# First projection two tiles ahead in the first layer; the eight-head layer's norm sums made by an accumulating DMA and scaled one product later

**Profile.** The page is one execution under the profiler, slowest core; times in us unless marked ns, Lnnn a source line. Parts: engine busy times, 40 slices in busy tenths (PEclk is TensorE's granted clock), DMA queues, the critical chain, the costliest instruction groups (busy, mean ns, idle before and its releaser), DMA issues.

```text
span 2402.2 us, 42488 instructions
## 1 busy us (share of the span) xinstructions
PE 2335.2 (97%) x18193; PEld 1478.7 (62%) x18193; DVE 1818.6 (76%) x2246; ACT 773.8 (32%) x1879; POOL 170.9 (7%) x202
## 2 busy tenths in 40 slices
PE   8998999999999999999999999999999999999998
PEld 6665699999999984433333333333333444587786
DVE  6888488889899989799999999999999611122323
ACT  4666511222223332013333312333322311233333
POOL 0000000000000000000000000123210210000000
PEclk9999999999999999999999999999999999999999
DMA  8999400111110113203444434455644642111221
GB/s 257 314 318 288 133 33 19 36 37 32 41 32 33 49 57 92 95 30 79 94 96 99 90 85 95 112 124 128 146 116 85 224 143 83 53 53 53 71 87 61
DMA packets 157630, 244.72 MB, mean 102 GB/s; under 512 B 84944, under 2 KB 87432, under 8 KB 157059
## 3 DMA queue, kind: packets, MB, share of 16 engines
q1 hardware_dynamic: 118819, 151.30, 21.1%
q0 software_dynamic: 12800, 64.76, 12.3%
q10 hardware_dynamic: 25824, 25.96, 3.4%
HBM read 131.65 MB, written 48.13 MB: 75 GB/s over the span
## 4 chain that ended last, share of the span: by engine, by line
PE 37%; DVE 13%; DMA 3%; issue 2%; ACT 1%; POOL 0%; SPq 0%; ACTq 0%; POOLq 0%; DVEq 0%; PEldq 0%
PE a_acc L1434 17%; DVE a_wgt L1334 11%; PE a_acc L1489 9%; PE a_acc L1476 4%; PE a_pz L1489 3%; PE a_pz L1459 3%; DMA a_w_nb<-a_wgt 2%; DVE a_turned L1314 1%; ACT a_wgt L1561 1%; DMA a_rho_b<-rho 1%; PE a_acc L1428 0%; POOL a_rstd L1508 0%; PE a_acc L1449 0%; DMA shared<-x 0%; DMA l_zres<-z 0%
## 5 line engine op out<-in xcount | busy, mean ns | idle before, releaser
L1434 PE MATMUL a_acc<-a_wgt,hbuf 128*32 128x416 f32 x9384 | 834.2, 515 | 18.1 <-DVE a_wgt L1334 17.8
L1434 PEld LDWEIGHTS a_acc<-a_wgt,hbuf 128*32 128x32 f32 x9384 | 297.6, 110 | 552.0 <-issue 462.2
L1085 PE MATMUL a_acc<-hbuf,a_wgt 128*128 128x129 f32 x5408 | 604.2, 275 | 2.0 <-DVE a_wgt L1052 2.0
L1085 PEld LDWEIGHTS a_acc<-hbuf,a_wgt 128*128 128x128 f32 x5408 | 604.0, 192 | 2.4 <-DVE a_wgt L1052 2.4
L1052 DVE SCALAR_TENSOR_TENSOR a_wgt<-shared,f_qj,adjT 128x512 f32<-128x512 f32 (+1 forms) x728 | 504.8, 710 | 59.1 <-PE a_acc L1085 4.8
L1334 DVE SCALAR_TENSOR_TENSOR a_wgt<-shared,f_qj,adjT 128x1664 f32<-128x1664 f32 x208 | 393.5, 1941 | 16.7 <-PE a_acc L1434 6.7
L1334 DVE SCALAR_TENSOR_TENSOR a_wgt<-a_rho_b,f_qj,adjT 128x1664 f32<-128x1664 f32 x208 | 391.9, 1940 | 15.9 <-ACT a_wgt L1561 8.6
L1489 PE MATMUL a_acc<-l_parts,l_cols 128*128 128x512 f32 x1040 | 255.2, 394 | 4.8 <-DVE shared L1388 1.9
L1489 PEld LDWEIGHTS a_acc<-l_parts,l_cols 128*128 128x128 f32 x1040 | 194.4, 187 | 53.9 <-issue 4.1
L1561 ACT ACTIVATE a_wgt<-a_wgt,f_Bj 128x1664 f32<-128x1664 f32 x60 | 101.0, 1684 | 308.1 <-DVE a_wgt L1334 198.1
L1647 ACT CAST l_cols<-adjT 128x512 fp32r<-128x512 uint8 (+1 forms) x208 | 112.2, 541 | 206.0 <-PE a_acc L1489 107.4
(11 more groups left out here) (203 smaller groups left out, 1719.9 us busy)
## 6 DMA issues: line engine op xcount, KB each, us to landing
a_w_nb<-a_wgt POOLq DMA_DIRECT2D x60, 832.0 KB, 6.3
shared<-in_adj_dram SPq DMA_DIRECT2D x25, 556.0 KB
l_rest<-in_adj_dram SPq DMA_DIRECT2D x25, 556.0 KB
l_rest<-in_adj_dram SPq DMA_DIRECT2D x25, 551.5 KB
shared<-x SPq DMA_DIRECT2D x39, 256.0 KB, 2.7
x<-l_x POOLq DMA_DIRECT2D x26, 256.0 KB, 4.0
a_xin<-x ACTq DMA_DIRECT2D x26, 256.0 KB, 2.7
x<-a_xin ACTq DMA_DIRECT2D x26, 256.0 KB, 2.0
```

Of the source, the lines that this page charges most:

```text
L1085: last = nc.tensor.matmul(bank[m][:, (i - i0) * (d + 1):(i - i0 + 1) * (d + 1)], wgt[n % W][:, i * P:(i + 1) * P], h[:, j, head, :], start ...
L1434: last = nc.tensor.matmul(acc[u % 2][k][32 * g:32 * g + 32, :].rearrange("p (t c) -> p t c", c=32), weights[k], streams[:, :, 32 * g:32 * ...
```

**Timings so far.**

| | us |
|---|---|
| median of 3 runs (2400.9 to 2405.35) | 2404.63 |
| the profiled execution, its own time | 2404.05 |
| its span on the core | 2402.2 |
| PE busy | 2335.2 (97%) |
| DVE busy | 1818.6 (76%) |
| ACT busy | 773.8 (32%) |
| POOL busy | 170.9 (7%) |

**Computes.**

```python
# layer 0
s = where(adj.sum(1) > 0, adj @ x[:, 0], 0)
x = layernorm(x + relu(x @ w_self.T + s[:, None] * w_neigh.sum(1)[None, :]))
# layer 1: attention with 4 heads of 128 over the neighbours, then elu
x = layernorm(x + elu(heads(softmax(mask(leaky_relu(si + sj), adj)) @ (x @ W))))
# layer 2: attention with 8 heads of 64
x = layernorm(x + heads(softmax(mask(leaky_relu(el + er), adj)) @ (x @ W_lin.T)))
# layer 3
agg = (adj > 0) @ x / max(deg, 1)
x = layernorm(x + relu(concat(x @ W_self + b_self, agg @ W_nb + b_nb) @ W_comb + b_comb))
```

**Patch.** Three places change.

1. **Layer 0.** Three x buffers instead of two (the third is `hmean`, so `prod` moves to a buffer in `F1.factors`). TensorE runs `project0(t + 2)` and `transpose0(t + 3)` behind `transpose1(t)`. VectorE runs the first of the three sums of tile t + 1 between the variance and the scaling of tile t. ScalarE converts the first part of tile t + 2 ahead of the root of tile t + 1, and both stand ahead of `turned1(t)`. The clearing of the lower rows for the last tile moves from VectorE to GpSimd, and SP loads the last x tile earlier in its list.
2. **End of the four-head layer.** Its last three tiles' operations on VectorE come in three of four loop bodies instead of in each.
3. **Eight heads.** `SUMMED` moves by one product. The residual sum is an accumulating DMA on GpSimd's queue (three x buffers, `r_in`), and VectorE's L1342 is gone. `norm` is split in `variance` and `scale_tile`: the unit's first tile is scaled behind the fifth scaled product, the third one in the next unit.

```diff
@@ layer0_block
-        xin = [sb(f"xin{i}", [P, D]) for i in range(2)]
+        xin = [sb(f"xin{i}", [P, D]) for i in range(2)] + [hmean[:]]
-        prod = hmean[:].bitcast(U8)
+        prod = F1.factors[:].rearrange("p f n -> p (f n)").bitcast(U8)
@@ sync
             def features(t, b):
-                if warm(t):
-                    sp.wait_ge(res_done, t - 1)
+                if t >= 3:
+                    sp.wait_ge(res_done, t - 2)
...
                 for k in range(NPART):
                     load_rows(t, k)
-                if exists(t + 1):
-                    features(t + 1, (t + 1) % 2)
+                    if t == T - 2 and k == 0:
+                        features(T - 1, (T - 1) % 3)
+                if t + 2 < T - 1:
+                    features(t + 2, (t + 2) % 3)
@@ gpsimd
+            def clear_x():
+                pool.wait_ge(res_done, T - 3)
+                pool.wait_ge(ones_set, 1)
+                nc.gpsimd.memset(xin[(T - 1) % 3][96:P, :], 0.0).then_inc(last_pad, 1)
+
+            def clear_rows(k):
+                pool.wait_ge(sum_done, NPART * (T - 2) + k + 1)
+                pool.wait_ge(conv_done, NPART * (T - 2) + k + 1)
+                pool.wait_ge(last_pad, k + 1)
+                nc.gpsimd.memset(rows[k][96:P, :], 0).then_inc(last_pad, 1)
@@ tensor
+            project0(1)
+            transpose0(2, 2)
             for t in range(T):
                 transpose1(t, t % 2)
-                if exists(t + 1):
-                    project0(t + 1)
                 if exists(t + 2):
-                    transpose0(t + 2, t % 2)
+                    project0(t + 2)
+                if exists(t + 3):
+                    transpose0(t + 3, t % 3)
                 project1(t)
@@ scalar
-            turned1(0)
             turned0(2)
-            for t in range(1, T):
-                root(t)
+            for t in range(T):
+                if exists(t + 2):
+                    convert(t + 2, t % 2, 0)
                 if exists(t + 1):
-                    convert(t + 1, (t + 1) % 2, 0)
-                projected(t - 1)
+                    root(t + 1)
+                if t > 0:
+                    projected(t - 1)
                 turned1(t)
@@ vector
             for t in range(T):
                 norm(t, t % 2)
+                if exists(t + 1):
+                    sums(t + 1, (t + 1) % 2, 0)
                 scale(t, t % 2)
@@ Projection2.vector
-            n = AT1[-1] + (t - 1) // 3
+            n = AT1[-1] + (t - 1) // 4
@@ last_layers_block
-    SUMMED = [1, 5, 9, 13, 17]
+    SUMMED = [2, 6, 10, 14, 18]
@@ vector
-                            nc.vector.tensor_tensor(xx[k % 2][:], xx[k % 2][:], xa[k % 2][:], ALU.add).then_inc(r_ready, 1)
@@ gpsimd
+            def residual(k):
+                pool.wait_ge(ln_in[k % 3], 16 * (k // 3) + 16)
+                pool.dma_start(xx[k % 3], att_t[k], accum_op=ALU.add).then_inc(r_in[k % 3], 16)
...
             for u in range(1, U):
                 tiles = list(first_half_tiles(u))
+                if len(first_half_tiles(u - 1)) == 3:
+                    root(first_half_tiles(u - 1)[2])
                 for i in range(1, 4):
+                    for k in tiles[i - 1:i]:
+                        residual(k)
                     add_scaled(u, i)
                 for k in tiles[0:1]:
                     root(k)
                 add_scaled(u, 4)
-                for k in tiles[1:]:
+                for k in tiles[1:2]:
                     root(k)
@@ scalar
-                    for k in tiles[0:1] if i == 3 else tiles[1:] if i == 4 else []:
-                        norm(k)
+                    if i == 0 and u > H + 1 and len(first_half_tiles(u - 1)) == 3:
+                        scale_tile(first_half_tiles(u - 1)[2])
+                    if i == 3 and tiles:
+                        variance(tiles[0])
+                    if i == 4 and tiles:
+                        scale_tile(tiles[0])
+                        for k in tiles[1:]:
+                            variance(k)
+                            if k == tiles[1]:
+                                scale_tile(k)
```

More of the change, by code:

```diff
@@ L100, in sem @@
             return new_sem(tag + name)
-        self.Bj, self.qj, self.rho = sb("Bj", [P, T, H]), sb("qj", [P, T, H]), sb("rho", [P, H, T])
+        self.factors = sb("factors", [P, 3, T * H])
+        self.Bj, self.qj = [self.factors[:, i, :].rearrange("p (t h) -> p t h", h=H) for i in range(2)]
+        self.rho = self.factors[:, 2, :].rearrange("p (h t) -> p h t", h=H)
         self.smax, self.smax_all = sb("smax", [P, H]), sb("smax_all", [P, H])
@@ L1159, in last_layers_block @@
         w_self = sb("w_self", [P, K, D])
-        xa, xx = [w_self[:, i, :] for i in range(2)], [w_self[:, 2 + i, :] for i in range(2)]
+        xx, scratch = [w_self[:, i, :] for i in range(3)], w_self[:, 3, :]
         mhalf, epsc = sb("mhalf", [P, 1]), sb("epsc", [P, 1])
@@ L1175, in last_layers_block @@
         rho_in = [sem(f"rho_in{i}") for i in range(2)]
[L1176 removed]
+        ln_in, r_in, ln_out = ([sem(f"{n}{i}") for i in range(3)] for n in ("ln_in", "r_in", "ln_out"))
         (const_ready, hB_ready, w_ready, w_used, acc_read, turned_ready, turned_read, link,
```

71 lines of the change are left out of this document (35 added, 36 removed).

**Forecast.** The prediction took VectorE's chain of sums, norm and scaling to bound layer 0 and TensorE to pace the eight heads. From 2404.05, layer 0's -8.3, the projection's -6 and the eight heads' -7 gave 2382.7, so 2383; range 2371 to 2397.

**After the run.** The kernel now needs 0.92% less time.

The changed kernel takes 2381.85 us (median of 4 runs, 2381.01 to 2382.21) against 2404.38 before (4 runs): a ratio of 0.9908, 95% interval 0.9891 to 0.9926. The forecast was 2383. Its profiled execution took 2382.21, with a span of 2380.4 (before 2402.2).

What follows compares the result with a forecast made beforehand.

Steps and rivals of the forecast that it cites:

- Layer 0's pace: Layer 0: first sum fills the wait for the root, a tile takes 7.98 us for 8.36; -9.1 over 24 tiles.
- TensorE's bound of 8.03: Layer 0: TensorE's steps per tile (0.49, 3.87, 3.67) make 8.03 us, the next limit after VectorE's 7.96.
- The last tiles: Layer 0's end: clears leave VectorE's path for GpSimd and the 0.43 wait for the projection goes; -3.6 us.
- the lock of the prediction: Eight heads: VectorE and GpSimd share ports by an exclusive lock, so a root waits for VectorE's run to end; no separate size.
- ScalarE's order at the end: Layer 0's end: `turned1` of tile 24 queues behind the last root and TensorE's `project1(24)` waits for it; +4.4 us.
- The projection: Between the attention layers: two waits of 2.38 go and the product of 5.40 returns to 3.60; -6 us, bounds 0 and -8.
- Eight heads: Units 9 to 13: L1342 and ScalarE's stand at the root go, less 6.7 for late adds; -7 us, bounds -13.75 and +12.
- the held root: Units 9 to 13: first tile's root lasts until VectorE's gap-free run ends, delaying the fourth add; one unit 5.1 us late.
- held in all five units: Rival, units 9 to 13: the first root is held in every unit, 5 x 5.1 = 25.5 us; total 2401.5; chance 0.13.
- held roots spread: Rival, units 9 to 13: third tile's root also held some 4.5 us, delaying four units' second scaled product; total 2419; chance 0.05.
- the 13.75: Units 9 to 13: 13.75 us over five clean units, the most to be won, from L1342 (8.9) and a held root.
- The DMA rival: Rival, layer 0: DMA sets the pace, a tile takes 8.25 us, layer 0 gains only 1.8; total 2389; chance 0.17.

Runs made afterwards that it cites:

- layer0_alone: The kernel before with only the change's layer 0 part (`layer0_block`): 2395.41 us, ratio 0.9965.
- end_order: The changed kernel with ScalarE's root of the last tile moved behind the turned tile 24: 2379.24 us, ratio to before 0.9895.
- copy_after: The changed kernel with layer 0's transposing DMAs replaced by plain ones (output of another graph), as control: 2378.79 us.
- copy_summed_old: The changed kernel with plain DMAs for layer 0's transposing ones and `SUMMED` back to [1, 5, 9, 13, 17]: 2380.83 us.
- copy_best: The changed kernel with plain DMAs, the last tile's root behind turned tile 24, and its rows 0 to 95 loaded without waiting for the clearing: 2388.88 us.
- copy_split: The kernel before with plain DMAs in layer 0 and only the eight heads' norm split: 2432.66 us, ratio 1.0115.
- copy_residual: The kernel before with plain DMAs in layer 0 and only the residual sums as accumulating DMAs (three x buffers): 2408.24 us, ratio 1.0021.

**Why the prediction was right.**

*Layer 0's pace.* Right in its cause, short in size: 22 tiles from the second L700 on take 174.20 for 184.53 us, -10.3, where -8.4 was the share of the -9.1. The moved sum filled the wait for the root, as forecast. The mis-sized term is TensorE's bound of 8.03: it added L509's duration (3.67) where the step to the next instruction is 3.51, and took 0.49 for the transposes, which is 0.43 without a wait. The four steps make 0.43 + 3.44 + 0.43 + 3.51 = 7.81. VectorE's own 7.96 was 7.82, since the reciprocal can start as soon as the sum ends (1.24 behind its start, not 1.33 + a gap).

The start of the layer, counted as nothing, gave 0.5.

*The last tiles.* -3.6 was forecast for them, with 0.7 of pace -4.3; -2.5 came. The clears did leave VectorE's path, but one of them held it: L717 took 1.25 for 0.55 beside the memset from 216.40 to 217.42. The same 1.25 beside a memset that started 0.05 or 0.06 earlier is in layer0_alone, end_order, copy_after, copy_summed_old and copy_best too, while the sums beside the next clear kept their 1.31. The Trainium skill, "SBUF — State Buffer", section "SBUF: two separate sides", says that VectorE in a two-port mode and GpSimd share ports by an exclusive lock, and that whichever starts first has them for the whole instruction. That is the lock of the prediction seen from the other side; the trace agrees that the later one was held, but L717 ended 0.28 behind the memset, less than its own 0.55, so a hold for the whole of it isn't shown, and no row says which mode L717 ran in. The DMA waits in the last tile were 2.91 for 0.93. With the new order they were never gone: 1.74 in end_order, 1.38 in copy_after, 2.98 in layer0_alone. The third clear still stands between the last sum and the load, as the prediction said, but it gave that no price.

*ScalarE's order at the end.* Forecast +4.4, measured +6.4 (15.72 us from the last L700 to the end for 9.34). The step was right, and end_order shows it (5.6 back); what the forecast lacks is the slow clock behind the wait that the order makes, 2.0.

*The projection.* -5.8 for -6: the waits went, and four of 0.21 to 0.24 stay. But the same loop bodies cost 1.2 to 1.6 at the slow clock at the start of the eight heads, which the forecast lacks: 0.65 in the first 7.8 us there for 0.77 in 7.3 before. What in the new bodies brings this on is open.

*Eight heads.* Units 9 to 13 gave -9.9 for -7. The step that failed is the held root. The prediction let a root end only with VectorE's gap-free run, and took one unit late by 5.1; in the changed kernel none was late. Each of the roots longer than 0.6 us, in both kernels, ends 0.41 to 0.46 us behind the end of some VectorE instruction, the first to the fourth from its start, in the midst of a gap-free run as well: the roots that end at 1625.72 + 6.52 = 1632.24 and 1636.04 + 1.90 = 1637.94 stand in a run from 1609.45 to 1641.24. Which of them lets it in, no run tells. The longest of the two kernels was 7.58 us. In unit 11 the root started 17.3 before the unit's sums, and an add lands in 6.6 (6.3 before): 10.7 us of room, more than any of their roots took. That none was held longer is no rule, though. In unit 13 of copy_split a root let nine of VectorE's instructions pass (16.76 us), in unit 13 of copy_summed_old eight (14.26), and there TensorE did wait for the fourth add, 3.09 and 1.03. So the mechanism of the rivals "held in all five units" and "held roots spread" exists; it struck once in each of two other versions, at less than 5.1, and that the changed kernel has none is not explained by anything in the prediction.

The second failing is in what makes up the 13.75: it lies in units 9 and 13 for the most part (5.96 and 5.55; 0.75 in each of the others), of which 1.7 and 1.4 are the slow clock behind TensorE's waits of 3.31 and 3.03. In unit 13 ScalarE stood at a held root, as the prediction read it. In unit 9 it stood 7.44 too, but there the root began 6.4 us after its variance was ready and lasted 1.04; what held up its start is open. L1342 itself, 8.9 us of VectorE's time, costs no more than the 0.75. That it also gives the root an opening fits the times in copy_residual, but the changed kernel, which has no L1342 either, has first roots of 2.23 in units 10 and 13.

Against the larger gain stand 3.2 us up to unit 8 that were not forecast: 1.6 up to unit 1, which come from the loop bodies, and 1.4 in unit 8, which is 54.26 long (52.86 before). With the old heads it takes 52.7 to 52.9, with the new ones 52.6 to 54.4; what sets it is open.

*The DMA rival* (a tile at 8.25) did not come: the 22 tiles take 7.92 on average at 334 GB/s, and only four of them were longer than 7.9.

*The total* was closer than its parts: the errors of -7.0 for -8.3, +3.2, -9.9 for -7 and the -2.5 of the self projection, which is chance, cancel to half a us. That is luck.
